# A bound on the row gathers of a graph layer's score pass, and source numbers above it for places of another block

### Which function is being tuned?

```python
Q = (enh @ Wq + bq).reshape(N, H, D)          # H = 4 heads, D = 64
K = (enh @ Wk + bk).reshape(N, H, D)
V = (enh @ Wv + bv).reshape(N, H, D)
mod_k = K[src] + 0.2 * rel[:, None, :]
scores = jnp.einsum('ehd,ehd->eh', Q[dst], mod_k) / D ** 0.5
seg_max = jax.ops.segment_max(scores, dst, num_segments=N)
ex = jnp.exp(scores - seg_max[dst])
w = ex / jax.ops.segment_sum(ex, dst, num_segments=N)[dst]
agg = jax.ops.segment_sum(w[:, :, None] * V[src], dst, num_segments=N)
```

### What was edited?

The source numbers of the tile stage are no longer held at 0 or above. A place whose edge is of another block (its local destination lies outside 0 to 127), or is padding, gets 2^20 added to its source number, by the same mask that marks it in the segment numbers. The numbers of the first 32 tiles, which fill the ring for the first time, are then set to 0 where they lie above half of that. Each gather carries a bound, the last row of the table; a row number above it is skipped and nothing is written to its place, which keeps what an earlier tile left there.

```diff
@@ stage_tiles, vector
-            nc.vector.tensor_scalar(src_f[:], field(0), 0.0, None, ALU.max).then_inc(S["src_set"], 1)
+            st.mark(nc.vector.tensor_copy(src_f[:], field(0)))
...
-            then(nc.vector.tensor_scalar(valid[:], low[:], 0.0, -float(1 << 20), ALU.is_gt, ALU.mult))
+            then(nc.vector.tensor_scalar(valid[:], low[:], 0.0, -float(FOREIGN), ALU.is_gt, ALU.mult))
+            nc.vector.tensor_tensor(src_f[:], src_f[:], valid[:], ALU.subtract).then_inc(S["src_set"], 1)
...
             dve.wait_ge(S["back"], 4)
+            then(nc.vector.scalar_tensor_tensor(out=M["src"][:, 0:RING // 2, :], in0=M["src"][:, 0:RING // 2, :],
+                                                scalar=float(FOREIGN // 2), in1=M["src"][:, 0:RING // 2, :],
+                                                op0=ALU.is_lt, op1=ALU.mult))
@@ stage_scores, gpsimd
-                                                     in_offset=bass.IndirectOffsetOnAxis(ap=index[:, g, b:b + 1], axis=0)
+                                                     in_offset=bass.IndirectOffsetOnAxis(ap=index[:, g, b:b + 1], axis=0),
+                                                     bounds_check=PBLK * P - 1, oob_is_err=False
                                                      ).then_inc(gathered[g], 16)
```

More of the change, by code:

```diff
@@ L42 @@
 BIG = 1.0e38
+FOREIGN = 1 << 20
 class Steps:
```

### What does the profiler show before the change?

One profiled execution on the slowest core, in us unless ns is written; L12 is line 12 of the kernel. 1 busy time (PEld: TensorE's weight loads), 2 busy tenths in 40 slices (PEclk: granted clock), 3 DMA queues, 4 the chain that ended last, 5 costly groups with the idle time before them and its releaser, 6 DMA issues. The chain is left out here.

```text
span 2688.0 us, 50400 instructions
## 1 busy us (share of the span) xinstructions
PE 2053.3 (76%) x11356; PEld 1424.0 (53%) x11357; DVE 1812.8 (67%) x3157; ACT 866.2 (32%) x2796; POOL 1455.5 (54%) x1358
## 2 busy tenths in 40 slices
PE   8945666666666666665666679999987999969997
PEld 4523443443443344343344457777775556558886
DVE  6864677777777777777777878788878787441121
ACT  4530111101101111111111267777763555542221
POOL 4646556666566566566566237777766444113432
PEclk9976777777777777777777889999999999989999
DMA  6648888888888888888889958888864463375441
GB/s 217 224 149 258 272 283 285 282 295 285 287 286 289 288 284 289 287 283 289 291 281 288 248 206 291 280 280 276 281 216 136 143 224 132 120 275 181 167 159 61
DMA packets 388110, 649.78 MB, mean 242 GB/s; under 512 B 40234, under 2 KB 235950, under 8 KB 387924
## 3 DMA queue, kind: packets, MB, share of 16 engines
q1 hardware_dynamic: 200132, 277.43, 31.4%
q0 software_dynamic: 77824, 262.55, 31.1%
q10 hardware_dynamic: 110096, 109.07, 11.6%
HBM read 471.00 MB, written 178.83 MB: 242 GB/s over the span
## 5 line engine op out<-in xcount | busy, mean ns | idle before, releaser
L721 POOL DMA_INDIRECT s_kv<-kv_d,s_index x832 | 792.6, 953 | 528.7 <-issue 230.3
L867 PE MATMUL s_q_ps<-q,s_is_dst 128*128 x2496 | 426.5, 319 | 240.8 <-issue 217.0
L867 PEld LDWEIGHTS s_q_ps<-q,s_is_dst 128*128 128x128 bf16 x2496 | 262.0, 110 | 350.8 <-issue 279.0
L1362 PE MATMUL a_sum_ps<-a_w,a_is_dst 128*128 128x260 f32 x1760 | 403.1, 387 | 20.6 <-DVE sums L1333 11.9
L771 DVE TENSOR_TENSOR s_key<-s_kv,s_rel_ps 128x1024 f32<-128x1024 f32 x208 | 252.6, 1214 | 241.3 <-remote 233.4
L1275 POOL TENSOR_TENSOR a_w<-a_v,a_w 128x512 f32<-128x512 f32 x220 | 299.3, 1366 | 165.9 <-ACT a_w L1232 107.1
L1362 PEld LDWEIGHTS a_sum_ps<-a_w,a_is_dst 128*128 128x128 f32 x1760 | 328.0, 191 | 95.7 <-issue 25.1
L776 DVE TENSOR_TENSOR s_key<-s_key,s_q_ps 128x1024 f32<-128x1024 f32 x208 | 253.9, 1221 | 95.5 <-remote 76.2
L671 ACT COPY scores<-s_part 128x32 f32 (+1 forms) x104 | 22.6, 218 | 864.0 <-DVE s_part L781 716.2
L1248 ACT ACTIVATE a_w<-a_v,a_w 128x64 f32<-128x64 f32 x1100 | 285.7, 335 | 3.6 <-DMA a_v<-v_d 3.6
L1309 DVE SCALAR_TENSOR_TENSOR a_is_dst<-node_of,first_node,a_col_ps 128x256 f32<-128x256 f32 x440 | 208.6, 475 | 82.7 <-PE a_sum_ps L1362 64.9
(11 more groups left out here) (308 smaller groups left out, 2879.8 us busy)
## 6 DMA issues: line engine op xcount, KB each, us to landing
a_v<-v_d SPq DMA_DIRECT2D x440, 256.0 KB, 3.7
v_d<-s_kv ACTq DMA_DIRECT2D x208, 512.0 KB
s_local<-local_d SPq DMA_DIRECT2D x106, 256.0 KB
xh_d<-h_hid SPq DMA_DIRECT2D x24, 1024.0 KB, 7.5
s_kind<-type_d SPq DMA_DIRECT2D x212, 64.0 KB
s_kv<-kv_d,s_index POOLq DMA_INDIRECT x832
kv_d<-pkv SPq DMA_DIRECT2D x50, 256.0 KB, 2.0
wd<-in_L_ffn_Wd SPq DMA_DIRECT2D x8, 1024.0 KB, 11.9
```

The source lines that it names most:

```text
L721: nc.gpsimd.indirect_dma_start(out=kv[:, g * GROUP + b, :], out_offset=None, in_=R["kv"], in_offset=bass.IndirectOffsetOnAxis(ap=index[:, ...
L867: ins = nc.tensor.matmul(q_ps[b][:, u, :], is_dst[:, h, e], M["q3"][:, bass.ds(regs[g % GROUPS * GROUP + u], 1), j, :] .rearrange("p a c - ...
L1362: ins = nc.tensor.matmul(sum_ps[(g * PAIRS + k) % BANKS][:], is_dst[:, g % WRING, 2 * k + u, :], w[:, g % WRING, 2 * k + u, :], start=(u = ...
```

### How long did it take before?

| | before |
|---|---|
| time, median of 3 runs | 2431.22 us (2427.8 to 2438.0) |
| span of the profiled execution | 2688.0 us |
| TensorE busy | 2053.3 us (76%) |
| VectorE busy | 1812.8 us (67%) |
| GpSimd busy | 1455.5 us (54%) |
| DMA, mean over the span | 242 GB/s, 649.78 MB |
| gathers of the score stage | 832, 792.6 us busy, 953 ns each |
| idle of GpSimd before them | 528.7 us |

### What did the forecast say?

The prediction took the DMA engines to bound the score pass. From 2431 us it took 11 (half of 22) for tile ends and 8 for the end tiles, and added 5 for later source numbers: 2417 us, 8 times in 10 between 2395 and 2450.

### What happened to the run time?

Change in run time: +0.94%.

The kernel became slower: 2454.01 us (median of 4 runs, 2450.61 to 2456.71) against 2431.89 (4 runs), a ratio of 1.0094 with a 95% interval of 1.0074 to 1.0114, so 22 us more.

A forecast was written before the change was run, and what follows sets the result against it.

The forecast's parts named there:

- the DMA engines are the limit of the pass: Score pass, about 196 to 1500 us: DMA engines 0.89 busy at 287 GB/s; GpSimd's gathers, one in 1.57 us, wait on transfers.
- the bound's cost is hidden: Score pass gathers: a bounded indirect DMA takes 41 ns more, hidden as long as GpSimd waits (1.29 against 1.57 us).
- the ends of the blocks' tiles: Across the score pass: about 3136 skipped rows, 6.4 MB or 22 us; half counted in case DMA engines serve fixed partitions.
- the 26 whole tiles of padding at the end: End of the score pass: they take 41 us, bounded at 31 by VectorE and 34 by GpSimd's issue; some 8 us go.
- the later source numbers: Tile stage: source numbers wait for the validity chain, so transposes start later and the first gather some 5 us later.
- The slower case: Score pass: with quicker timed transfers GpSimd limits; 34 us for bounds plus 5, about 2465 us; slower given 0.22.

### Why was the prediction wrong?

The main cause of the measured outcome: in the timed runs GpSimd's issue of the 832 gathers sets the pace of the score pass, and a gather with a bound costs it about 50 ns more. With the bound put in alone and no row skipped, the kernel took 2472.8 us against 2433.8, 39 us more. The rows that are skipped at the end of the pass give some 19 us back, and the change ends 22 us slower.

Below, the drain is the time from the end of the last gather on GpSimd to its first work of the next stage, in which the last transfers land.

Point by point:

- **That the DMA engines are the limit of the pass and GpSimd waits for them: this step failed.** It was read from a profiled execution of 2688 us, in which the DMA engines moved 287 GB/s and a gather came every 1.57 us. A second profile of the same kernel spanned 2431.5 us, as the timed runs do, so the first was not long because a profiler was at work. In the second a gather comes every 1.26 us, which is its 0.95 us and the gap of 0.30, and GpSimd has no wait before a gather longer than that gap. With 800 of the 832 gathers skipping all their rows, 196 MB fewer than in the change, the DMA share fell to 0.48 and the time was 2458.7 us, no faster than the change.
- **That the bound's cost is hidden while GpSimd waits: wrong, as it hung on that step.** Its size was taken from a bounded scatter beside an unbounded gather of a later stage, 41 ns. On the gathers themselves the medians are 949 and 998 ns, so 49 ns and 41 us in all. The gap between gathers stayed at 0.30 us.
- **That skipping the ends of the blocks' tiles gives 22 us, of which half was counted: it gives nothing that the runs show.** With the ends loaded and only the padding skipped the ratio was 1.0094, that of the whole change. The half was taken off because the skipped rows are a tile's last partitions and some DMA engines might have as much to load as before; no run tests that, and in the middle of the pass the DMA engines' work had no price either way.
- **That the 26 whole tiles of padding at the end give 8 us: the place was right, the size and the reason were not.** Their rows give some 19. With the padding skipped as well as the bound in place the kernel took 2454.7 us against 2472.8 with the bound alone, and the drain was 7.2 us against 26.0. The forecast took the tiles to be issued faster; they are issued no faster, and what goes is the drain. That drain was so long in the main because every place of the padding read row 0: with the padding on 128 different rows, nothing skipped and no bound, the kernel took 2417.7 us against 2431.6, and the drain was 10.0 us against 28.1.
- **That the later source numbers cost 5 us: right in kind, too large.** With the change's order of work and neither bound nor skipped rows the kernel took 2436.1 us against 2433.8, 2.4 more (0.5 to 5 by the interval). In the traces this order starts the transposes 5 us later, as forecast, counted from the reading of the source numbers, but the first gather only 3.0 us later (13.59 us after the reading against 10.56). Which of the steps between takes up the rest was not separated.
- **The slower case, GpSimd as the limit at about 2465 us, had the mechanism that the runs show,** and its clue was in the text: the profiled execution was 257 us longer than the timed ones. It was given a chance of 0.22 and left out of the sum. Its terms were off too. It had 34 us for the bound where 41 were measured in the gathers, and near nothing for the end of the pass where 19 were measured; 2431 + 34 + 5 is 2470, so its 2465 holds some 5 us for the end that the text doesn't work out. That it came within 11 us of the measured time is in part luck, since the errors have opposite signs.

By terms, in the measured numbers: + 39 for the bound and + 2.4 for the order by the times of those two runs, - 19 for the drain by the traces (26.0 to 7.2), which makes 22 us, each good to a few us. The second profile of before and that of after say much the same: the last gather starts 40.8 us later (1245.6 to 1286.4), the drain is 20.9 us shorter (28.1 to 7.2), and the next stage starts 20.0 us later (1274.6 to 1294.65). The remaining 3.4 us between the two spans lie behind the score pass, a stretch that took 1156.9 to 1160.9 us in the eight traces.

The Trainium skill ("DMA: Bandwidth & Descriptors", section "SWDGE vs HWDGE vs iDMA") says that the GpSimd cores compute a descriptor pair for each operation of a DMA before an engine moves bytes. The traces agree in that a gather's time on GpSimd does not go with the bytes that are moved: a median 1002 ns where nearly all rows are skipped, 999 in the change. Whether it goes with the number of indices no run here shows, as every gather has 128.

### What carries over to other kernels?

Where the profiled execution is much longer than the timed ones, its waits need not be those of the timed runs, as they were not here: take a second profile before anything is summed from them, and ask which engine would set the pace if the transfers were as quick as the timed ones need. A gather that GpSimd issues has a price for each call that no skipped row gave back here, so put nothing into a call that is repeated 832 times. To leave out whole calls instead of rows, the 26 of the padding, would by an estimate from the pace of 1.26 us save up to 33 us of issue; no run here did that, and VectorE, at 279.69 of 300 us, stands close behind. Padding indices should point to different rows: that gave 18 us of the drain back, about what skipping those rows gave, without the bound's 39 us, and it is the one variant here that was faster than the kernel before.

### What was not expected of the hardware?

- Two profiled executions of one kernel spanned 2688.0 and 2431.5 us. In the middle of the pass the first moved 287 GB/s at a DMA share of 0.89, the second 358 at 1.01; the gathers' own time on GpSimd was the same, 949 ns. The cause is open.
- A bound makes an indirect DMA of 128 rows 49 ns longer on GpSimd (949 to 998, medians) with no row skipped, 53 ns (1002) with nearly all skipped, and adds a register move of 29 ns, which stays inside the gap of 0.30 us.
- Gathers that read one row of 2 KB 128 times over move 208 to 219 GB/s at a full DMA share, beside the other transfers of the pass; with 128 rows it is 346. The cause is open.
